# Twelve decoder sublayers on one core: attention keys prepared early, mlstm gates on rows of batch and head, and a new order of stages

## What was changed

The keys, their norm and the masked values of `mha` depend on the context alone. They become a sublayer of their own (`ctx`) ahead of `bin`, held in other buffers; the values get a ninth column of ones per head, so that the sum of the exponentials comes out of the product with the values, and VectorE's sum over 1024 elements goes. In `mls`, the gates stand on 32 partitions for each batch (8 heads, twice, and 16 empty) with 64 rows each, instead of 8 partitions with 256; scans, exponentials and the argument product follow. The mean of `h` is taken from the values ahead. In `moe` the router's last bias comes in as a row of its weights, and the first net's first product runs ahead of the logits, which lie in the other bank; a routed net comes first and the shared net third (`IN_TURN`), and the second net in turn takes the biases. `ffn` does the like. Ranks take fewer steps. `fst` and `lha` wait by halves (a bank) instead of for both. The rows of two units are loaded ahead of the weights. All orders are new.

```diff
+def ctx_pe(k, pe, u):
+    yield "mha_ctx"
+    need(k, pe, "mha")
+    if u.round:
+        pe.wait_ge(*u.previous("ffn_x"))
+    elif u.n in (2, 3):
+        pe.wait_ge(k.folded, 1)
+    pe.wait_ge(k.ctx_loaded[u.s], 32 * (u.round + 1))
...
+    yield "mha_kT_psum"
+    pe.wait_ge(*u.done("mha_k"))
...
 def mha_dve(k, dve, u):
-        yield f"mha_sum{j}"
-        dve.wait_ge(*u.done(f"mha_exp{j}"))
-        now = step(v.tensor_reduce(sl.t[:, 16:32], heads(sl.d[:, :]), AX.X, ALU.add))
...
 def moe_pe(k, pe, u):
-    mm(sl.b1[0:32, 0:256], w["Wr1"], sl.yT[:, :], start=True, stop=True).then_inc(u.signals("moe_router"), 1)
+    mm(sl.b1[0:33, 0:256], w["Wr1"], sl.yT[:, :], start=True, stop=True).then_inc(u.signals("moe_router"), 1)
+    yield from nets_first_pe(k, pe, u, "moe")
     yield "moe_logits"
     for j in range(TILES):
-        mm(sl.b0[:, 8 * j:8 * j + 8], sl.c[0:32, tok(j)], w["Wr2"], start=True, stop=False)
-        last = mm(sl.b0[:, 8 * j:8 * j + 8], k.ones[0:1, :], w["br2"], start=False, stop=True)
+        last = mm(sl.b1[:, 8 * j:8 * j + 8], sl.c[0:33, tok(j)], w["Wr2"], start=True, stop=True)
...
 def mls_pe(k, pe, u):
-    for j, src in enumerate((sl.yT, sl.ctxT)):
-        last = mm(sl.b0[0:40, 0:256], w["WfiT"][:, 40 * j:40 * j + 40], src[:, :], start=(j == 0), stop=(j == 1))
+    for n in range(2):
+        for b in range(SLOT_BATCHES):
+            for j, src in enumerate((sl.yT, sl.ctxT)):
+                last = mm(sl.b0[32 * b:32 * b + 32, n * SEQ:(n + 1) * SEQ], w["WfiT"][:, 64 * j + 32 * n:64 * j + 32 * n + 32],
+                          src[:, bat(b)], start=(j == 0), stop=(j == 1))
...
-    for b in range(SLOT_BATCHES):
-        j = b // HALVES
-        cd = (sl.c, sl.d)[j][:, (b % HALVES) * 512:(b % HALVES + 1) * 512]
-        last = mm(sl.ps[half(b), j, :], sl.b[:, 256 + b * SEQ:256 + (b + 1) * SEQ], cd, start=True, stop=True)
+    for b in (0, 3, 2, 1):
+        r = slice(32 * b, 32 * b + 32)
+        last = mm(sl.ps[half(b), b // HALVES, :], sl.b[r, 320:384], sl.c[r, 0:512], start=True, stop=True,
+                  tile_position=(32 * b, (b % HALVES) * SEQ))
...
 def mls_dve(k, dve, u):
-    for j, dst in enumerate((sl.c, sl.d)):
-        last = v.tensor_tensor(dst[32:40, :].rearrange("p (b h t) -> p b h t", b=HALVES, h=MLS_HEADS),
-                               spread(sl.b[0:8, 512 + j * P:512 + (j + 1) * P].rearrange("p (b t) -> p b t", b=HALVES), 2, MLS_HEADS),
-                               spread(k.const["minus_delta8"].rearrange("p (h t) -> p h t", h=MLS_HEADS), 1, HALVES),
-                               ALU.mult)
+    now = step(v.tensor_scalar(sl.b[:, 256:320], top, k.const["less_second"], k.const["of_first"], ALU.mult, ALU.add))
+    dve.wait_ge(step.sem, now)
+    v.tensor_tensor(sl.c[:, 0:512].rearrange("p (h t) -> p h t", h=MLS_HEADS), spread(sl.b[:, 256:320], 1, MLS_HEADS),
+                    spread(k.const["head_of_row"], 2, SEQ), ALU.mult).then_inc(u.signals("mls_arg"), 1)
...
 def in_turn(programs, order, products=None):
+    for place, letter in enumerate(order.replace("\n", "")):
+        if products and (letter in "cd" or letter in order[0:place]):
+            products = list(products) and None
...
-                load_sync(k, sp, 0, "x", k.x_loaded)
-                load_sync(k, sp, 0, "ctx", k.ctx_loaded)
-                for name in ("tree", "one", "dia", "lin", "ttt", "mha", "moe"):
+                for n in (0, 1):
+                    load_sync(k, sp, n, "x", k.x_loaded)
+                sp.dma_start(weights["mha"][:, :], packs["mha"]).then_inc(k.loaded["mha"], 16)
+                for n in (0, 1):
+                    load_sync(k, sp, n, "ctx", k.ctx_loaded)
+                for name in ("tree", "one", "dia", "lin", "ttt"):
                     sp.dma_start(weights[name][:, :], packs[name]).then_inc(k.loaded[name], 16)
-                for n in range(1, SLOTS):
+                for n in (2, 3):
...
-                fold_pe(k, pe)
-                in_turn([pe_program(k, pe, u) for u in units()], ORDER["pe"])
+                in_turn([pe_program(k, pe, u) for u in units()], ORDER["pe"], fold_pe(k, pe))
```

More of the change, by code:

```diff
@@ L177, in done, with previous @@
         return self.finished[engine][self.s], self.round * self.plan.count[engine] + self.plan.place[stage]
+    def previous(self, stage):
+        engine = self.plan.engine[stage]
+        return self.finished[engine][self.s], (self.round - 1) * self.plan.count[engine] + self.plan.place[stage]
     def signals(self, stage):
@@ L184, in signals, with in_turn @@
         return self.finished[engine][self.s]
-def in_turn(programs, order):
+def in_turn(programs, order, products=None):
     for program in programs:
         next(program)
-    for letter in order.replace("\n", ""):
+    for place, letter in enumerate(order.replace("\n", "")):
+        if products and (letter in "cd" or letter in order[0:place]):
+            products = list(products) and None
         next(programs[ord(letter) - ord("a")], None)
@@ L402, in statistics_dve, with rstd_pool @@
     last.then_inc(u.signals(f"{name}_stats"), 1)
-def rstd_pool(k, pool, u, given, stage, count):
+def rstd_pool(k, pool, u, given, stage, count, at=0):
     g, sl = k.nc.gpsimd, u.sl
@@ L516, in bin_pe @@
     mm, sl = k.nc.tensor.matmul, u.sl
-    yield from normalise_pe(k, pe, u, "bin", free=k.folded if u.n in (2, 3) else None)
+    yield from normalise_pe(k, pe, u, "bin", after="mha_k")
     yield "bin_scores"
@@ L551, in mha_pe, with ctx_act, ctx_dve, mha_pool @@
     last.then_inc(u.signals("mha_ctx"), 1)
+    yield "mha_kT_psum"
+    pe.wait_ge(*u.done("mha_k"))
+    for j in range(TILES):
+        last = k.nc.tensor.transpose(sl.b1[:, tok(j)], sl.e[:, 512 + j * P:512 + (j + 1) * P], k.ident)
+    last.then_inc(u.signals("mha_kT_psum"), 1)
+def ctx_act(k, act, u):
+    w, sl = k.w["mha"], u.sl
+    yield "mha_kT"
+    act.wait_ge(*u.done("mha_kT_psum"))
+    need(k, act, "mha")
+    k.nc.scalar.activation(sl.d[:, 768:1024], sl.b1[:, 0:256], ACT.Identity, bias=w["beta"],
+                           scale=w["gamma"]).then_inc(u.signals("mha_kT"), 1)
+def ctx_dve(k, dve, u):
+    v, sl, step = k.nc.vector, u.sl, k.dve_step
+    yield "mha_kstats"
+    dve.wait_ge(*u.done("mha_ctx"))
+    for j in range(TILES):
+        last = v.bn_stats(sl.stats[:, 2 + j, :], sl.b0[:, tok(j)])
+    now = step(last)
+    v.tensor_tensor(mha_values(sl)[:, 0:MHA_D].rearrange("p e b h -> p b h e"),
+                    sl.b1.rearrange("p (b h e) -> p b h e", b=SLOT_BATCHES, e=MHA_D),
+                    spread(k.const["parity8"].rearrange("p (h e) -> p h e", e=MHA_D), 1, SLOT_BATCHES), ALU.mult)
+    dve.wait_ge(step.sem, now)
+    for j in range(TILES):
+        last = v.bn_aggr(sl.mv[:, 2 + j, :], sl.stats[:, 2 + j, :])
+    last.then_inc(u.signals("mha_kstats"), 1)
+    yield from statistics_dve(k, dve, u, "bin", None)
+    yield "mha_k"
+    dve.wait_ge(*u.done("mha_krstd"))
+    for j in range(TILES):
+        last = v.tensor_scalar(sl.e[:, 512 + j * P:512 + (j + 1) * P], sl.b0[:, tok(j)], sl.mv[:, 2 + j, 0:1],
+                               sl.rstd[:, 2 + j:3 + j], ALU.subtract, ALU.mult)
+    last.then_inc(u.signals("mha_k"), 1)
+def mha_pool(k, pool, u):
+    yield from normalise_pool(k, pool, u, "mha")
+    yield from rstd_pool(k, pool, u, "mha_inner_stats", "mha_inner_rstd", TILES)
+def mha_pe(k, pe, u):
+    mm, w, sl = k.nc.tensor.matmul, k.w["mha"], u.sl
     yield from normalise_pe(k, pe, u, "mha")
@@ L557, in mha_pe @@
     last.then_inc(u.signals("mha_q"), 1)
-    yield "mha_qkT_psum"
-    pe.wait_ge(*u.done("mha_qk"))
-    for j in range(2 * TILES):
+    yield "mha_qT_psum"
+    pe.wait_ge(*u.done("mha_qn"))
+    for j in range(TILES):
         last = k.nc.tensor.transpose(sl.b0[:, tok(j)], sl.a[:, tok(j)], k.ident)
-    last.then_inc(u.signals("mha_qkT_psum"), 1)
+    last.then_inc(u.signals("mha_qT_psum"), 1)
     kh = sl.b[:, :].rearrange("p (h t) -> p h t", h=4)
@@ L737, in weightsT_pe, with weightsT_act @@
     for j in range(TILES):
-        last = k.nc.tensor.transpose(sl.b1[0:count, tok(j)], w[:, j, :], k.ident)
+        last = k.nc.tensor.transpose(sl.ps[0:count, bank, tok(j)], w[:, j, :], k.ident)
     last.then_inc(u.signals(f"{name}_wT_psum"), 1)
-def weightsT_act(k, act, u, name, count, scale):
+def weightsT_act(k, act, u, name, count, scale, bank=1):
     sl = u.sl
@@ L745, in weightsT_act, with bias_of, nets_first_pe @@
     act.wait_ge(*u.done(f"{name}_wT_psum"))
-    k.nc.scalar.activation(sl.wT[0:count, :], sl.b1[0:count, 0:SLOT_TOKENS], ACT.Copy,
+    k.nc.scalar.activation(sl.wT[0:count, :], sl.ps[0:count, bank, 0:SLOT_TOKENS], ACT.Copy,
                            scale=scale).then_inc(u.signals(f"{name}_wT"), 1)
+def bias_of(b1, e, f):
+    return b1[:, e * FF + f:e * FF + f + 1]
+IN_TURN = {"moe": (1, 2, 0, 3, 4, 5, 6, 7, 8), "ffn": (0, 2, 1, 3, 4, 5)}
+BIASED = 2
+def nets_first_pe(k, pe, u, name):
+    sl = u.sl
+    yield f"{name}_h0a"
```

(128 more changed lines are left out.)

472 lines of the change are left out of this document (232 added, 240 removed).

## The program it belongs to

```python
x = x + L0_attn(norm(x))          # bin: attention on signs, tanh, causal
x = x + L0_xattn(norm(x), ctx)    # mha: 16 heads of 8, q and k normalised, softmax over 64 keys
x = x + L0_ffn(norm(x))           # moe: one shared net and 8 routed (top 2), 128->512->128, silu
x = x + L1_attn(norm(x))          # lin: linear attention with a gate
x = x + L1_xattn(norm(x), ctx)    # one: one head over the context
x = x + L1_ffn(norm(x))           # tree: 256 leaves, products of branch probabilities
x = x + L2_attn(norm(x))          # lha: 8 heads of 64, softmax of q and of k
x = x + L2_xattn(norm(x), ctx)    # mls: mlstm, below
x = x + L2_ffn(norm(x))           # fst: 8 nets of 64, top 2, gelu
x = x + L3_attn(norm(x))          # ttt: two chunks, low-rank update
x = x + L3_xattn(norm(x), ctx)    # dia: one context row for each row
x = x + L3_ffn(norm(x))           # ffn: 2 shared and 4 routed nets (top 2), relu

# mlstm: q is the normed row; k and v are the context; 8 heads of 16
ig, fg = gate_in @ igate_w.T + igate_b, gate_in @ fgate_w.T + fgate_b   # per row and head
c     = cumsum(log_sigmoid(fg))                       # along the 64 rows
log_D = where(t <= s, c[s] - c[t] + ig[t], -inf)
D     = exp(log_D - max_t(log_D))
C     = (q @ k.T / 4) * D
h     = (C / (max(abs(sum_t(C)), exp(-max_t(log_D))) + 1e-6)) @ v
out   = (h - mean(h)) / sqrt(var(h) + 1e-5) * norm_w  # per head
```

## The kernel as it stood

| | before |
|---|---|
| median of three runs | 2029.16 us |
| the profiled execution's own time, its span | 2028.1 us, 2026.3 us |
| mean granted TensorE clock | 0.959 |
| TensorE busy | 1870.2 us (92%) |
| TensorE weight loads (overlap) | 1536.8 us (76%) |
| VectorE busy | 1445.8 us (71%) |
| ScalarE busy | 1045.3 us (52%) |
| GpSimd busy | 384.1 us (19%) |
| share of the chain that ended last | PE 74%, DVE 16%, ACT 4%, POOL 2% |
| largest lines in that chain | L781 20%, L769 19% (the nets of moe and ffn) |

### Profiler output for the unedited kernel

One profiled execution on the slowest core, in us unless ns is written; L12 is line 12 of the kernel. 1 busy time (PEld: TensorE's weight loads), 2 busy tenths in 40 slices (PEclk: granted clock), 3 DMA queues, 4 the chain that ended last, 5 costly groups with the idle time before them and its releaser, 6 DMA issues.

```text
span 2026.3 us, 40330 instructions
## 1 busy us (share of the span) xinstructions
PE 1870.2 (92%) x15974; PEld 1536.8 (76%) x15974; DVE 1445.8 (71%) x4635; ACT 1045.3 (52%) x2155; POOL 384.1 (19%) x646
## 2 busy tenths in 40 slices
PE   4899998899999999789999999978999999898999
PEld 3688875677888878467888887756778898675788
DVE  4744678887666777887776667878676657788764
ACT  1356764543466666533346666744334656655432
POOL 2100123222101122223110102232211011222220
PEclk9699999998999999879999999979999999998999
DMA  7000000000000000000000000000000000000000
GB/s 294 1 1 1 1 2 1 6 12 7 12 6 6 1 2 1 1 7 9 9 17 1 6 1 2 1 7 1 17 6 12 1 6 1 1 1 1 2 1 11
DMA packets 11277, 24.34 MB, mean 12 GB/s; under 512 B 1232, under 2 KB 9936, under 8 KB 10576
## 3 DMA queue, kind: packets, MB, share of 16 engines
q1 hardware_dynamic: 11088, 21.76, 3.0%
HBM read 19.66 MB, written 2.10 MB: 11 GB/s over the span
## 4 chain that ended last, share of the span: by engine, by line
PE 74%; DVE 16%; ACT 4%; POOL 2%; issue 2%; DMA 1%; SPq 0%; DVEq 0%; ACTq 0%
PE ps L781 20%; PE ps L769 19%; PE ps L1352 2%; PE ps L577 2%; PE ps L440 2%; PE ps L590 2%; PE ps L584 1%; DVE y L426 1%; PE ps L1512 1%; PE ps L1373 1%; PE ps L1243 1%; PE ps L1519 1%; PE ps L1251 1%; PE ps L1364 1%; PE ps L1197 1%
## 5 line engine op out<-in xcount | busy, mean ns | idle before, releaser
L409 POOL TENSOR_SCALAR rstd<-mv 128x2 f32<-128x2 f32 (+1 forms) x224 | 55.9, 249 | 1403.4 <-DVE mv L401 1137.9
L781 PE MATMUL ps<-w_moe,e 128*128 128x128 f32 x2304 | 305.2, 278 | 5.4 <-ACT e L852 5.2
L781 PEld LDWEIGHTS ps<-w_moe,e 128*128 128x128 f32 x2304 | 284.4, 192 | 27.5 <-issue 10.9
L852 ACT ACTIVATE e<-ps,w_moe 128x256 f32<-128x256 f32 x576 | 236.7, 476 | 125.8 <-PE ps L769 124.3
L769 PE MATMUL ps<-yT,w_moe 128*128 128x256 f32 x1152 | 295.9, 386 | 3.7 <-DVE x L805 3.4
L769 PEld LDWEIGHTS ps<-yT,w_moe 128*128 128x128 f32 x1152 | 202.4, 191 | 42.4 <-issue 16.4
L781 PE MATMUL ps<-w_ffn,e 128*128 128x128 f32 x1536 | 209.4, 281 | 5.5 <-DVE e L1743 2.7
L781 PEld LDWEIGHTS ps<-w_ffn,e 128*128 128x128 f32 x1536 | 191.3, 193 | 20.3 <-issue 10.8
L769 PE MATMUL ps<-yT,w_ffn 128*128 128x256 f32 x768 | 198.7, 387 | 4.0 <-DVE x L805 3.7
L805 DVE SCALAR_TENSOR_TENSOR x<-ps,w,x 128x128 f32<-128x128 f32 x384 | 114.8, 341 | 99.5 <-PE ps L781 98.8
L448 ACT COPY yT<-ps 128x256 f32<-128x256 f32 x176 | 64.7, 372 | 221.0 <-PE ps L440 220.2
(11 more groups left out here) (361 smaller groups left out, 3733.6 us busy)
## 6 DMA issues: line engine op xcount, KB each, us to landing
w_moe<-w_moe_dram SPq DMA_DIRECT2D x1, 4714.5 KB, 18.7
w_ffn<-w_ffn_dram SPq DMA_DIRECT2D x1, 3152.0 KB, 16.9
ctxv<-ctxv_dram SPq DMA_DIRECT2D x16, 136.0 KB, 2.5
x<-x_dram SPq DMA_DIRECT2D x16, 128.0 KB, 2.3
ctxT<-ctxT_dram SPq DMA_DIRECT2D x16, 128.0 KB, 2.3
out_dram<-x SPq DMA_DIRECT2D x16, 128.0 KB, 1.7
w_const<-w_const_dram SPq DMA_DIRECT2D x1, 1325.5 KB, 5.7
w_lha<-w_lha_dram SPq DMA_DIRECT2D x1, 1088.0 KB, 9.1
```

Of the source, the lines that this page charges most:

```text
L409: now = k.pool_step(g.tensor_scalar(sl.rstd[:, 0:count], sl.mv[:, 0:count, 1], EPS, None, ALU.add))
L781: last = mm(out, sl.e[:, f * 256 + j * P:f * 256 + (j + 1) * P], w[f"W2_{e}"][:, f * P:(f + 1) * P], start=(f == 0), stop=(f == FF - 1 and ...
L852: last = a.activation(sl.e[:, f * 256:(f + 1) * 256], sl.ps[:, (e + h) % 2, (f % 2) * 256:(f % 2 + 1) * 256], ACT.Silu, bias=w["b1"][:, e ...
```

## Forecast, written ahead of the run

TensorE, busy 1870.2 of 2026.3 us, was taken to set the end, VectorE's work counting only where TensorE waits. Terms 30 + 15 + 14 + 15 = 74 us off 2029 gave about 1955 us, range 1905 to 2000.

## On the chip

The edit saved 3.7% of the run time.

The changed kernel takes 1956.45 us (median of four runs, 1951.72 to 1958.55) against 2029.6 us: a ratio of 0.9629, 95% interval 0.9616 to 0.9642. That is 73 us less. The profiled execution has a span of 1956.7 us and a mean granted TensorE clock of 0.964.

The account below looks back on a forecast made before the run.

Parts of the forecast that it names:

- 30 us of TensorE's own work: On TensorE: smaller argument product saves 23 us, router's bias product 12.0 us, gates cost 5 us more; together 30 us less.
- 15 us at the start: First 50 us, 28.9 us of TensorE waits: rows, context and attention's weights loaded first let two units run, saving 15 us.
- 14 us of waiting for the mlstm's argument: TensorE's 15.5 us wait for two eight-partition VectorE products, which become one over all partitions, nearly vanishes: 14 us saved.
- 15 us of waiting behind normalised rows: TensorE's 33.3 us of waits behind normalised rows, only partly helped by a shorter VectorE queue: 15 us saved.
- The router's separate bias product: In the router, the separate bias product on TensorE goes, saving 12.0 us.
- the gates: In the mlstm, sixteen products of 64 columns instead of two of 256: 5 us more TensorE work.
- The argument product: In the mlstm, 512 columns kept but 128 rows cut to 32, in different row strips: 23 us of 45.8 saved.
- the products folded ahead: At the start, these still hold TensorE until their weights land, so not all of the 28.9 us goes.
- The way to the other side: New order on four in-order engines fits poorly, adding over 75 us of waits, ending near 2040 us; chance of slower 0.07.

## Review

### Why the prediction was right in its time and wrong in most of its terms

The forecast was 1955 us, and the kernel took 1956.45 us. The sum had four terms: 30 us of TensorE's own work, 15 us at the start, 14 us of waiting for the mlstm's argument, and 15 us of waiting behind normalised rows. The total came out, but not by these terms: two of them counted the same waits, two came out at about half, and one hid a wrong sign. A higher clock (0.959 before, 0.964 after: one less the clock, times the span, is an estimate of 13 us less) and a shorter wait at the kernel's end (11.3 us), which had no term, made up for it. That the time fell so near is luck.

**The main cause is VectorE's work that goes, in a sequence of stages fitted to it: TensorE waits less, and its clock is higher.** In the changed kernel, two unused pieces of VectorE work were put back: the attention's sum over 1024 elements, and two products ahead of the mlstm's argument. VectorE was busy for 61.2 us more, of the 103.2 us that it had lost. The kernel then took 2002.7 us: 46 of the 73 us were gone. TensorE's idle time rose by 27.1 us to 157.7 us, as much as in the kernel before (156.1), and its wait for the argument from 7.6 to 27.0 us. The other part of the loss was busy time, 14.9 us more for the same products, at a mean granted clock of 0.956 in place of 0.964. The attention's sum alone cost 26 us.

**The step failed by which VectorE's work is priced from the list of TensorE's waits.** The forecast gave 29 us to all waits on VectorE, read from the two largest rows of VectorE's waits. Neither row was worth that. The wait for the argument fell by 7.9 us (15.5 to 7.6), where 14 us was forecast. The wait behind normalised rows fell by 14.3 us (33.3 to 19.0), near the 15 us of the forecast, but 10.8 us of its 33.3 us lay in the first 50 us, whose idle time was already a term of its own: there the wait fell to 2.9 us, and from 200 to 1800 us only from 17.6 to 16.1 us. So the sum counted the same waits twice. In all, the idle time between 200 and 1800 us was 98.2 us (100.8 before), as smaller waits took the place of the long ones. A list of waits tells where an engine stood, not what a shorter chain is worth once the stages are set anew, and it does not show the clock. The Trainium skill says in "Perfetto Trace Analysis", section Identifying the Most-Contended Engine, that matmul busy share is not a good measure of how close TensorE is to its limit. The runs fit that: TensorE was busy for 93% of the changed kernel, and the time still followed VectorE's work at about 0.75 us for each us put back (46 / 61.2).

**The term for TensorE's own work, 30 us, failed as a gain.** Its size in busy time came out near (34.8 us less), by two misses that offset each other. The router's separate bias product was put at 12.0 us, but overlapped with the product beside it, and the pair fell by 8.1 us (17.7 to 9.6); the gates were put at 5 us more and took 5.9 us less (17.8 to 11.9). The argument product fell by 20.8 us (42.7 to 21.9, overlaps counted once) for 23 us forecast. But with the argument product alone put back to 128 rows, the changed kernel took 1955.25 us, no longer than with 32-row strips. The product was busy 14.9 us longer, and the mean granted clock was 0.971 in place of 0.964, which over the span is an estimate of 13.8 us. The clock has two levels here, 1.2 and 2.4 GHz: the kernel before was granted 0.50 from 50 to 75 us and 1.00 from 150 to 200 us. By the mean clock, the kernel with the strips was at the lower level for an estimated 141 us, and with all rows for 113 us. In the kernel before, the strips and the missing bias product took 26.9 us of work away and brought 12 us; there the clock explains little of the rest in the median (0.955 in place of 0.956), and what does is not known. The Trainium skill says in "TensorE: Matmul & The Clock Gate", section What's actually happening: "the default state is throttled, and activity releases the throttle." Two runs of the changed kernel agree with it: with more rows in the argument product the clock was higher (0.971), and with VectorE's work put back, where TensorE idled 27.1 us more, it was lower (0.956).

**The start, 15 us, was half of that in the stretch it was read from.** TensorE's idle time in the first 50 us fell from 28.9 to 21.6 us, 7.3 us, and in the first 100 us from 36.1 to 24.3 us, 11.8 us. The forecast had the products folded ahead still hold TensorE until their weights land. They do not: that wait, 13.8 us, is gone, and one of 8.6 us for the context rows of the early keys came in. The new order of the loads alone, put into the kernel before, brought 8 us (2023.63 us). At the other end, idle time after 1800 us fell from 18.1 to 6.8 us, for which the forecast had no term, and no run shows which part of the change did it.

**The way to the other side was real, and the sequence avoided it.** The forecast named a sequence that sets the stages against each other. The new code in the sequence before took 2069.57 us, and the old code in the new sequence 2214.25 us; both are slower than the old kernel. So in these runs neither half alone is the gain. In the kernel before and its own sequence, 54.0 us less VectorE work brought only 16 us.

An estimate from these runs shows how the parts compare. VectorE's work was worth 0.3 us for each us in the old sequence (16 / 54.0) and 0.75 in the new (46 / 61.2), so the 103.2 us that went are worth 31 to 78 us. TensorE's work was worth 0 in the new sequence and 0.45 in the old (12 / 26.9), so its 34.8 us are worth 0 to 16 us. The loads are worth 8 us.

What stays open: the pieces were put back into a sequence made without them, which can make them look dearer than they are (0.75 us for each us), and taken out of one made with them, which can make them look cheaper (0.3); that their worth lies between is argued, not shown. The two products put back stand in the chain ahead of the mlstm's argument, so that run does not tell VectorE's load from the length of that chain. Open is also how much a new sequence for the old code would have brought if it had been made with the same care: the two crossed runs set the stages that only one kernel has by rule, so they show that code and sequence belong together, not what the best sequence for each is worth. The router's bias and the gates were not put back alone in the changed kernel, and the early keys and the order of the nets were not tried alone.

### What to carry to other kernels

In a kernel whose engines follow fixed lists, price a change by the chain between two products of the busiest engine, and make the lists anew with it: the same code was 1956 us in its own sequence and 2070 us in another. Before waits are added up, look where in time each lies: 10.8 of 33.3 us stood here in two terms. Before TensorE's busy time is booked as a gain, count overlapping groups once, put the work back in one place, and look at the granted clock of several executions beside the time.

### What the runs showed of the hardware that was not expected

- In the changed kernel, less TensorE work went with a lower granted clock: strips of 32 rows in place of 128 cut one product from 36.8 to 21.9 us and brought nothing, at a clock of 0.964 to 0.968 in place of 0.969 to 0.976 (four executions each). In the kernel before, with 26.9 us of work taken out, the ten executions lay at 0.941 to 0.957 and those of the kernel as it was at 0.949 to 0.959, which is not clear of their spread.
- More VectorE work lowered it too: with 61.2 us of it put back, TensorE did the same products in 14.9 us more busy time, at a clock of 0.951 to 0.956 in place of 0.964 to 0.968 (four executions each).
- Sixteen products of 64 columns for each unit, in four bands of 32 output rows, were busy for 11.9 us in all, where two of 256 columns over 40 output rows took 17.8 us, though they stream twice the columns.
- VectorE takes as long for 1024 elements on 8 partitions as on 128: 1.21 us for the old argument's products (8x1024) and 1.22 us for the subtraction ahead of the exponentials (128x1024). Putting the batches on other partitions with a quarter of the elements made a scan 0.32 us in place of 0.77 us.
